# Signals carried by VectorE's own instructions, shorter VectorE instructions, and scaled adds by row tile, in a four-layer graph network

## What was changed

Most signals of VectorE are now carried by the instruction whose result they announce, in place of that instruction's own count, and the separate signal is gone. Where VectorE needs the result itself, it waits for the same semaphore. Three semaphores (the flag's, the result's, and one count of `misc_free`) are merged into others. The sort's first two stages for row tiles 4 to 7 and the two wide columns are two instructions each where they were one (1024 and 512 elements for 1536). The weighing of three slots at a time and the sum of three pairs are three instructions of 512 elements each. Layer 1's output and the small network's output are scaled and added to x by one instruction for each row tile (8 of 64 elements, the scale one value for each partition), where one instruction scaled all into another tile and a second added it.

```diff
--- before.py
+++ after.py
@@ -85,6 +85,7 @@
     KEY = numbered(turns, [("b", "place"), ("p", "over"), ("b", "compact"), ("b", "pairs")]
                   + [("b", f"row{t}") for t in range(4)] + [("b", "cross")] + [("b", f"row{t}") for t in range(4, T)])
     MISC = numbered(turns, [("c", "spread"), ("c", "hid.0"), ("c", "hid.1"), ("c", "mlp")])
+    MISC_FREED = numbered(turns, [("c", "hid.0"), ("c", "hid.1"), ("c", "mlp")])
     PROD = numbered(turns, [("d", "lin3"), ("b", "lin0"), ("b", "lin1"), ("b", "v1"), ("b", "v2"), ("b", "v3")])
     PARTS = numbered(turns, [("b", "v1"), ("b", "v2"), ("b", "v3"), ("c", "h3"), ("n", "h0")])
     NORM = numbered(turns, [("b", "norm1"), ("n", "norm0"), ("c", "norm3"), ("b", "norm2")])
@@ -230,12 +231,11 @@
         h2_ready, h2_in_slot = sem("h2_ready"), sem("h2_in_slot")
         h2_stored = [sem(f"h2_stored{i}") for i in range(2)]
         rows_listed = sem("rows_listed")
-        flag_ready, over_ready = sem("flag_ready"), sem("over_ready")
+        over_ready = sem("over_ready")
         gathered = [[sem(f"gathered{i}_{k}") for k in range(2)] for i in range(2)]
         slots_read = sem("slots_read")
         wide_summed = sem("wide_summed")
         lower_sorted, lower_copied = sem("lower_sorted"), sem("lower_copied")
-        result_ready = sem("result_ready")
         out_done = sem("out_done")
         v_step, pool_step, slow_step = sem("v_step"), sem("pool_step"), sem("slow_step")
         slow_to_pe, slow_to_v = sem("slow_to_pe"), sem("slow_to_v")
@@ -269,7 +269,8 @@
                 first = 3 * SLOTS - 1 - first - (n - 1) * step
             return slots[:, first:first + (n - 1) * step + 1:step, cols]
 
-        NARROW_1, THE_REST = slice(0, F // 2), slice(F // 2, COLS * C)
+        NARROW_1, NARROW_2, WIDE = slice(0, F // 2), slice(F // 2, F), slice(F, COLS * C)
+        THE_REST = slice(F // 2, COLS * C)
 
         def pairs_of(par, first, upper, cols):
 
@@ -345,7 +346,7 @@
                              tiles(h2[g % 2])).then_inc(h2_stored[g % 2], 16)
 
...
@@ -649,7 +650,7 @@
                 at_least(pe, key_free, KEY[name, g] - 1)
 
             def misc_turn(name, g):
-                at_least(pe, misc_free, MISC[name, g])
+                at_least(pe, misc_free, MISC_FREED[name, g])
 
             def transpose_adjacency(g):
                 for t in range(T):
@@ -780,7 +781,7 @@
 
             def spread_wide(g):
                 pe.wait_ge(wide_summed, g + 1)
-                misc_turn("spread", g)
+                misc_turn("hid.0", g)
                 for t in range(T):
                     for k in range(3):
                         last = nc.tensor.matmul(ps_misc[:, t * C:(t + 1) * C],
@@ -789,6 +790,8 @@
                 last.then_inc(misc_full, 1)
 
             def hidden_rows(g, i):
+                if i == 0:
+                    pe.wait_ge(agg_ready, g + 1)
                 misc_turn(f"hid.{i}", g)
                 pe.wait_ge(tr_free, TR[f"agg.{i}", g] + 1)
                 settle(pe)
@@ -796,7 +799,7 @@
                                  start=True, stop=True).then_inc(misc_full, 1)
 
...
@@ -979,7 +982,7 @@
             step(v.memset(scale[:, :], 0.25 / PAD))
 
...
@@ -1074,8 +1077,7 @@
             def norm_begin(name, g):
                 total, less_mean, _, _ = stat_of(name)
                 step(v.tensor_reduce(total, tiles(x[g % 4]), AX.X, ALU.add))
-                step(v.tensor_scalar(less_mean, total, -1.0 / C, None, ALU.mult))
-                dve.sem_inc(mean_ready, 1)
+                v.tensor_scalar(less_mean, total, -1.0 / C, None, ALU.mult).then_inc(mean_ready, 1)
 
             def norm_scale(name, g, scale_by=None):
                 rstd, less_mean, shift, std = stat_of(name)
@@ -1083,15 +1085,13 @@
                 step(v.reciprocal(rstd, std))
                 if scale_by is not None:
                     step(v.tensor_tensor(rstd, rstd, scale_by, ALU.mult))
-                step(v.tensor_tensor(shift, less_mean, rstd, ALU.mult))
-                dve.sem_inc(rstd_ready, 1)
+                v.tensor_tensor(shift, less_mean, rstd, ALU.mult).then_inc(rstd_ready, 1)
 
             def split(value_and_rest, last):
                 value, rest = value_and_rest[:, :, 0:C], value_and_rest[:, :, C:2 * C]
                 tops = top_halves(value_and_rest)
                 step(v.tensor_tensor(rest, value, tops[:, :, 0:C], ALU.subtract))
-                step(v.tensor_tensor(last[:, :, 0:C], rest, tops[:, :, C:2 * C], ALU.subtract))
-                dve.sem_inc(parts_ready, 1)
+                v.tensor_tensor(last[:, :, 0:C], rest, tops[:, :, C:2 * C], ALU.subtract).then_inc(parts_ready, 1)
 
...
@@ -1164,40 +1164,44 @@
                 step(v.tensor_copy(parts_w[:, 0, :], agg_w[:, :]))
                 step(v.tensor_tensor(agg_w[:, :], agg_w[:, :], parts_w[:, 0, :], ALU.subtract))
                 step(v.tensor_copy(parts_w[:, 1, :], agg_w[:, :]))
-                step(v.tensor_tensor(parts_w[:, 2, :], agg_w[:, :], parts_w[:, 1, :], ALU.subtract))
-                dve.sem_inc(wide_summed, 1)
-
-            def weigh(g, first, n, wire, gap):
+                v.tensor_tensor(parts_w[:, 2, :], agg_w[:, :], parts_w[:, 1, :], ALU.subtract).then_inc(wide_summed, 1)
+
+            def weigh(g, at, rank):
                 par = g % 2
                 if par:
-                    wire = SLOTS - 1 - wire - (n - 1) * gap
-                values = wires(par, first, n, 1, slice(0, F)).rearrange("p s (t c) -> p s t c", t=T)
-                w = weight[g % 2][:, 0:T, wire:wire + (n - 1) * gap + 1:gap].rearrange("p t r -> p r t")
-                st.done(v.tensor_tensor(values, values, w.unsqueeze(3).to_broadcast([P, n, T, C]), ALU.mult))
+                    rank = SLOTS - 1 - rank
+                values = tiles(wires(par, at, 1, 1, slice(0, F))[:, 0, :])
+                w = weight[g % 2][:, 0:T, rank]
+                st.done(v.tensor_tensor(values, values, over_c(w), ALU.mult))
 
             def weigh_odd(g):
-                weigh(g, 2, 3, 1, 2)
+                weigh(g, 2, 1)
+                weigh(g, 3, 3)
+                weigh(g, 4, 5)
 
             def weigh_even(g):
-                weigh(g, 10, 3, 2, 2)
+                weigh(g, 10, 2)
+                weigh(g, 11, 4)
+                weigh(g, 12, 6)
 
             def weigh_last(g):
-                weigh(g, 15, 1, 7, 1)
+                weigh(g, 15, 7)
 
             def narrow_sum(g):
                 par = g % 2
                 F_COLS = slice(0, F)
                 st.wait()
-                odd, even = wires(par, 2, 3, 1, F_COLS), wires(par, 10, 3, 1, F_COLS)
-                step(v.tensor_tensor(odd, odd, even, ALU.add))
                 one, two, three, last = [wires(par, s, 1, 1, F_COLS)[:, 0, :] for s in (2, 3, 4, 15)]
+                for odd, at in ((one, 10), (two, 11), (three, 12)):
+                    st.done(v.tensor_tensor(odd, odd, wires(par, at, 1, 1, F_COLS)[:, 0, :], ALU.add))
+                st.wait()
                 st.done(v.tensor_tensor(agg, tiles(one), tiles(two), ALU.add))
                 step(v.tensor_tensor(three, three, last, ALU.add))
-                step(v.tensor_tensor(agg, agg, tiles(three), ALU.add))
-                dve.sem_inc(slots_read, 1)
-
...
@@ -1206,30 +1210,30 @@
                 dve.wait_ge(key_full, KEY[name, g] + 1)
                 return key_half(name, g)
 
-            def free_key():
-                dve.sem_inc(key_free, 1)
+            def key_read(name, g):
+                dve.wait_ge(key_free, KEY[name, g] + 1)
 
             def degrees(g):
                 par = g % 2
                 dve.wait_ge(root_ready, g + 1)
                 st.done(v.tensor_scalar(wide[par][:, :], deg, SLOTS - 0.5, None, ALU.is_gt))
                 st.done(v.reciprocal(d0[par], root[:, :]))
-                step(v.tensor_scalar(s_root, root[:, :], 1e-7, None, ALU.add))
-                dve.sem_inc(wide_ready, 1)
+                v.tensor_scalar(s_root, root[:, :], 1e-7, None, ALU.add).then_inc(wide_ready, 1)
+                dve.wait_ge(wide_ready, g + 1)
                 st.done(v.tensor_reduce(wide_count[par][:, :], wide[par][:, :], AX.X, ALU.add))
                 step(v.reciprocal(d1[par], s_root))
                 step(v.tensor_tensor(d1_sq[par], d1[par], d1[par], ALU.mult))
 
             def select_wide(g):
-                step(v.tensor_tensor(place[:, :], read_key("place", g)[:, 0:T], wide[g % 2][:, :], ALU.mult))
-                free_key()
-                step(v.tensor_tensor(select[:, :, :], places[:, :].unsqueeze(1).to_broadcast([P, T, P]),
-                                     place[:, :].unsqueeze(2).to_broadcast([P, T, P]), ALU.is_equal))
-                dve.sem_inc(select_ready, 1)
+                v.tensor_tensor(place[:, :], read_key("place", g)[:, 0:T], wide[g % 2][:, :], ALU.mult)\
+                    .then_inc(key_free, 1)
+                key_read("place", g)
```

(108 more changed lines are left out.)

## The computation

```python
def reference(x, adj, nodemask, L0_kernel, W, b, W1, b1, W2, b2, w3, b3):
    h = relu(layernorm(x))                       # layer 0
    x = x + relu(D0 @ (adj + I) @ D0 @ (h @ L0_kernel))
    h = relu(layernorm(x))                       # layer 1, G = D1 @ (adj + I) @ D1
    x = x + concat([h, G @ h, G @ G @ h, G @ G @ G @ h]) @ W.T + b
    h = relu(layernorm(x))                       # layer 2
    a = dilate(adj + I, mask)                    # rows with over 10 neighbours drop some
    # for each node and channel the 0.25, 0.5 and 0.75 quantiles of the neighbours' h,
    # interpolated, weighted 0.25, 0.5, 0.25
    agg = weighted_quantiles(h, a > 0)
    x = x + (relu((h + agg) @ W1 + b1) @ W2 + b2) * mask
    h = relu(layernorm(x))                       # layer 3
    return x + adj @ (h @ w3) + b3
```

## The kernel as it stood

| | |
|---|---|
| time, median of 3 runs | 1851.67 us (1849.76 to 1852.83) |
| profiled execution | 1848.78 us, its span 1847.0 us |
| PE busy | 1377.5 us (75%) |
| VectorE (DVE) busy | 1471.5 us (80%), 2491 instructions |
| ScalarE (ACT) busy | 826.6 us (45%) |
| GpSimd (POOL) busy | 1304.7 us (71%) |
| the gathers, L436 on POOL | 1152, 1292.9 us, mean 1122 ns |
| issue time before the gathers | 349.0 us |
| granted TensorE clock, mean | 0.828 |

### Its profile

The page is one execution under the profiler, slowest core; times in us unless marked ns, Lnnn a source line. Parts: engine busy times, 40 slices in busy tenths (PEclk is TensorE's granted clock), DMA queues, the critical chain, the costliest instruction groups (busy, mean ns, idle before and its releaser), DMA issues.

```text
span 1847.0 us, 26217 instructions
## 1 busy us (share of the span) xinstructions
PE 1377.5 (75%) x8997; PEld 802.5 (43%) x8997; DVE 1471.5 (80%) x2491; ACT 826.6 (45%) x2340; POOL 1304.7 (71%) x1196
## 2 busy tenths in 40 slices
PE   2878768797878788787979788787979788780404
PEld 1454435455444455445444444444544545440202
DVE  1345788889898898889898888889898988988352
ACT  5354436354454646354544546354553546230202
POOL 2027787877777777878777777778787777878720
PEclk9888869797988979797988989797988879795555
DMA  4123433324333343325344334324343433222220
GB/s 143 57 54 83 71 80 64 59 60 97 58 75 81 64 92 63 71 47 98 58 75 81 69 87 64 76 44 95 59 74 82 71 86 31 28 31 28 26 15 6
DMA packets 106625, 120.25 MB, mean 65 GB/s; under 512 B 71486, under 2 KB 71614, under 8 KB 106430
## 3 DMA queue, kind: packets, MB, share of 16 engines
q0 software_dynamic: 36864, 37.82, 20.1%
q1 hardware_dynamic: 69566, 79.98, 13.7%
HBM read 109.27 MB, written 8.45 MB: 64 GB/s over the span
## 4 chain that ended last, share of the span: by engine, by line
DVE 53%; POOL 16%; issue 12%; PE 9%; ACT 6%; DMA 4%; DVEq 1%; POOLq 0%; SPq 0%; ACTq 0%
POOL slots L436 15%; DVE lists L1281 6%; DVE slots L1101 5%; DVE slots L1100 5%; PE ps_tr L687 3%; DMA slots<-h_rows,row_no 3%; DVE slots L1176 2%; DVE stat_norm L1076 2%; DVE low L1093 2%; DVE y_mid L1092 2%; ACT h L524 2%; PE ps_tr L695 2%; ACT z_mid L514 1%; DVE y_mid L1323 1%; PE ps_prod L706 1%
## 5 line engine op out<-in xcount | busy, mean ns | idle before, releaser
L436 POOL DMA_INDIRECT slots<-h_rows,row_no x1152 | 1292.9, 1122 | 459.3 <-issue 349.0
L687 PE MATMUL ps_tr<-adj_t,y_mid 128*128 128x512 bf16 x1024 | 278.6, 415 | 44.2 <-DVEq L1094 41.5
L495 ACT ACTIVATE columns_t<-ps_tr 128x512 f32<-128x512 f32 (+1 forms) x160 | 93.2, 591 | 337.5 <-PE ps_tr L695 289.7
L1100 DVE TENSOR_TENSOR slots<-slots 128x512 f32<-128x512 f32 (+3 forms) x160 | 174.7, 1092 | 63.4 <-DMA slots<-h_rows,row_no 53.5
L514 ACT ACTIVATE h<-x,stat_norm 128x64 f32<-128x64 f32 x384 | 128.0, 335 | 142.1 <-DVEq L1078 142.1
L687 PEld LDWEIGHTS ps_tr<-adj_t,y_mid 128*128 128x128 bf16 x1024 | 100.3, 105 | 198.1 <-issue 124.2
L1101 DVE TENSOR_TENSOR slots<-slots 128x512 f32<-128x512 f32 (+3 forms) x160 | 173.3, 1083 | 0.0
L1281 DVE MAX8 lists<-ps_key 128x8 f16<-128x1024 f32 x128 | 157.8, 1233 | 17.9 <-DVE lists L1281 0.5
L660 PE MATMUL ps_tr<-ident_h,adj_n 128*128 128x128 f16 x1024 | 102.3, 266 | 80.0 <-ACT adj_t L495 40.3
L695 PE MATMUL ps_tr<-adj_t,low 128*64 128x512 bf16 x1024 | 141.6, 400 | 0.0
L549 ACT ACTIVATE merged<-xc 128x256 f32<-128x256 f32 (+2 forms) x48 | 24.2, 505 | 249.8 <-DVEq L1153 249.6
(11 more groups left out here) (210 smaller groups left out, 2546.6 us busy)
## 6 DMA issues: line engine op xcount, KB each, us to landing
adj_f<-in_adj SPq DMA_DIRECT2D x128, 512.0 KB, 4.8
slots<-h_rows,row_no POOLq DMA_INDIRECT x1152, 3.1
x<-in_x SPq DMA_DIRECT2D x16, 256.0 KB, 3.0
h_rows<-h SPq DMA_DIRECT2D x16, 256.0 KB, 4.0
out<-x SPq DMA_DIRECT2D x16, 256.0 KB, 2.6
xc<-in_L_gnn_W SPq DMA_DIRECT2D x1, 64.0 KB
w_sb<-in_L_gnn_W SPq DMA_DIRECT2D x2, 32.0 KB
h_rows<-zeros SPq DMA_DIRECT2D x2, 32.0 KB, 1.5
```

Of the source, the lines that this page charges most:

```text
L436: pool.indirect_dma_start(out=slots[:, slot_of(par, s), t * C:(t + 1) * C], out_offset=None, in_=table[par][:, :], in_offset=bass.Indirect ...
L495: act.activation(dst, view, ACT.Copy, scale=scale).then_inc(tr_free, 1)
L687: nc.tensor.matmul(dst[:, :], top_halves(pair_of)[:, j, :], adj_t[g % 3][:, columns[j]], start=(j == 0 and not begun), stop=False)
L1100: st.done(v.tensor_tensor(low_to, first, second, ALU.min))
```

## Forecast, written ahead of the run

GpSimd's gathers were taken to bound the kernel: about 2.5 us a turn less, 40 us in 16 batches, plus 3 to 5 us in the last turns, gave 1808 us, between 1788 and 1834 us 8 times in 10.

## Timing with the edit

The edit saved 4.1% of the run time.

The changed kernel takes 1774.43 us (median of 4 runs, 1771.74 to 1775.77) against 1850.72 us before: a ratio of 0.9585, 95% interval 0.9568 to 0.9602. It is 76 us faster.

A forecast was written before the change was run, and what follows sets the result against it.

The forecast's parts named there:

- What bounds the kernel: Middle of the kernel: GpSimd's 72 gathers a batch make 103 us, a whole turn; VectorE waits for them only 1.04 us.
- 5.4 us in 16 turns: VectorE, each turn: some 45 separate signals at 0.12 us are 5.4 us, hidden after about a microsecond.
- What the pieces do: Gathers beside VectorE's cut instructions: shorter instructions mean shorter stalls, if a gather waits for the instruction it meets to end.
- both turns' lengths after the change: Middle turns: VectorE's work falls from about 102 to 98 us, the turn becomes about 100.6 us, still GpSimd's.
- the size of the stalls taken off: Gathers, each turn: cutting seven 1.76 us instructions and dropping two SBUF-only adds takes off a fifth, about 2.5 us.
- the squares of the lengths: Gather stalls: taken to grow with the squares of VectorE's instruction lengths; the change takes off a fifth.
- the 13 us of stalls a turn: Gathers before the change: at 0.95 + 0.30 us, 72 would take 90 us; 13 us a turn are stalls.
- the signals' and adds' effect on the gathers: Middle turns: signals shorten only VectorE; dropping two SBUF-only adds is part of the 2.5 us a turn off stalls.
- 3 to 5 us at its end: Last turns, without gathers: the removed signals give 3 to 5 us.
- the 0.16 forecast: VectorE: each of the ten extra pieces costs about 0.16 us.
- The rival that was named: Gathers wait for whole VectorE bursts: pieces help nothing, bursts lengthen 0.5 us a turn, 1860 us; any slower result given 0.04.

## Looking back

### Why the prediction was right in its mechanism and wrong in its size

**What bounds the kernel: right.** The prediction said that GpSimd's gathers set the turn of 103 us and that VectorE stood only a microsecond behind. With the signal changes alone VectorE got its time back and spent it waiting for gathers, 87.7 us in 11 turns, and the kernel took 1830 us: 21 us less, not the 86 us (5.4 us in 16 turns) that the prediction priced the removed signals at on VectorE. They were worth still more there, 7.7 us a turn.

**What the pieces do: right.** The main cause of the gain is that a gather is held up by the VectorE instruction it meets, if both of its inputs lie in SBUF, and the change made those instructions shorter. Of the slow gathers 426 of 430 before the change, and 398 of 404 after it, ended 0.82 us after the end of such an instruction. The gathers' mean fell from 1122 to 1059 ns, 73 of the 76 us. A two-input instruction of 2.28 us added to each turn cost 18 us (it held up 15 gathers for 21 us), a one-input reduction of 2.27 us 1 us, and the two-input work in four pieces 4 us.

**That the parts need each other: half said.** The pieces alone in the kernel before cost 3 us (1854 us): they shortened the gathers by 59 ns just as in the full change, but VectorE then set the turn, and GpSimd's idle time before the gathers grew by 72 us. The signals make VectorE short enough for the gathers' gain to count; beside signals and adds the same pieces gained 46 us. The prediction had both turns' lengths after the change, 98 us for VectorE and 100.6 for the gathers, but did not say that without the signals nothing would come of the pieces.

**The step that failed: the size of the stalls taken off, "about 2.5 us a turn".** The gathers lost 63 ns x 72 = 4.5 us a turn, 73 us in 16. The term was built on the squares of the lengths, as if gathers met the instructions at random, and scaled to the 13 us of stalls a turn of the kernel before. Redone over all such instructions of the two traces, the squares fall by 17%, 2.2 us a turn, of which the cut instructions are 2.0. These were worth 3.3: the instructions of 1536 elements held up 105 gathers for 71 us, their pieces 18 us. Leaving the pieces out of the changed kernel cost 27 us for the sort's and 18 us for those of weighing and sum, 46 us or 2.9 us a turn for both.

The gathers do not meet the instructions at random. A held gather ends 0.82 us after the instruction, and the next one starts 0.30 us later and has its access 0.13 us after that: 1.25 us after the instruction's end. The two further pieces that follow a first one are over by then, 1.24 us behind it. Of the 48 third pieces in the weighing and the sum none held up a gather, while each of the 105 instructions of 1536 elements that ran before the last gather, 1.76 us long, held up one. So cutting an instruction that is longer than the gathers' spacing was worth more than the squares say. Nor do shorter pieces help wherever they are put: six more, put where the instructions were longest, made the kernel 8 us slower, and another six, placed by a replay of the gathers against VectorE's recorded turn, made it 17 us faster.

**The second missed term: the signals' and adds' effect on the gathers.** The prediction gave the signals next to nothing in the middle of the kernel and 3 to 5 us at its end, and the adds a small part of its 2.5. The signals alone made the kernel 21 us faster, of which 12 ns off a gather are 14 us; with the adds as well it was at 1820 us, 31 us below the start, though the adds alone gave nothing and leaving them out of the changed kernel cost 3 us, which is not clear of noise. Why fewer stalls are met when VectorE's order is tighter is not settled: gathers may meet other instructions, or pass free while VectorE waits its 8 us a turn, and no run separates the two.

**Two sizes on VectorE.** The removed signals were worth 7.7 us a turn and not 5.4, which is why its turn came to 96 us and not 98; both are hidden behind the gathers. A piece costs 0.08 us within its burst (three of 512 elements take 1.93 us together, one of 1536 takes 1.76), and over the whole turn 0.10 to 0.15 us (ten of them added 1.0 us beside signals and adds, 1.5 us alone), a little under the 0.16 forecast. VectorE waits 2.7 us a turn, as the forecast turns imply (100.6 - 98).

**The rival that was named**, that gathers wait for whole bursts of VectorE work, is out: four two-input instructions back to back cost 4 us where one over the same elements cost 18, and they held up 4 gathers for 0.8 us where the one held up 15 for 21.

### What to carry to other kernels

Where GpSimd issues indirect DMAs back to back, look at the spread of one gather's duration: a median of 0.95 us and a mean of 1.12 us here were 204 us of stalls, and they show in no idle time. Look up which VectorE instruction ends at a fixed distance before each slow gather ends; then shorten or re-aim the instructions with two SBUF inputs, and leave reductions, row maxima and instructions with an input in PSUM as they are. Begin with the instructions that are longer than the distance at which the gathers come: those of 1.76 us against 1.25 us gave the most here. When two engines are within a per cent of each other, relieve both in one trial: of the change's 76 us the pieces alone gave nothing (3 us slower) and the signals alone 21. And try piece lengths against the rhythm of the other engine rather than taking the shortest: six blind pieces cost 8 us, six aimed ones gained 17.

### What the runs showed of the hardware

A gather was held up at one point only, 0.13 us after its start. If a VectorE instruction with two SBUF inputs was then under way, the gather ended 0.82 us behind its end: 426 of 430 slow gathers before, 398 of 404 after. VectorE instructions that began after a gather's access, in its last 0.8 us, did not lengthen it (236 gathers before met only such two-input instructions, and 3 were slow), and reductions, row maxima and instructions with an input in PSUM held up none of the gathers checked: 119 met a row maximum, 27 a reduction for the norm, 30 a product read from PSUM, in the kernel before. One kind of one-input instruction did hold gathers up: the comparison of 1024 16-bit values with a scalar, which takes only 0.49 us, held up 5 of the 8 it met in the changed kernel, again until 0.82 us after its end. The Trainium skill ("SBUF — State Buffer", section "Who interferes with whom") lists such instructions among those that can take the shared ports in their fast modes; by that rule, the trace agrees.

Independent instructions of VectorE in a row cost little for being cut: three of 512 elements took 1.93 us together against 1.76 us for one of 1536, that is 0.08 us for each further piece. Over a whole turn ten further pieces cost 1.0 to 1.5 us.

A separate signal instruction on VectorE put about 0.12 us before the next instruction; carried by the instruction itself it put nothing that shows, and 8 small scaled adds in a row took 1.61 us where a scaling and an add had taken 1.53 us with the signal between.
